# A four-layer graph network: layer 0 by plain scatters into a table sorted by source tile, and one-hot sums

### What does this kernel compute?

```python
edge_index = jnp.stack([src, dst])
h = jnp.maximum(_layernorm(x), 0.0)
x = x + _L0_gnn_ref(h, L0_gnn_weight, L0_gnn_bias, src, dst, edge_weight)
# layer 0:  support = h @ weight
#           msgs = vals[:, None] * support[cols]      (cols = dst, sorted)
#           out = segment_sum(msgs, rows) + bias      (rows = src, in no order)
h = jnp.maximum(_layernorm(x), 0.0)
x = x + _L1_gnn_ref(h, ...)   # 16 relations, summed by dst
x = x + _L2_gnn_ref(h, ...)   # attention, softmax over all edges
x = x + _L3_gnn_ref(h, ...)   # attention, softmax by dst
```

### What does the change do?

`scatter_edges` and `finish_scatter` give way to `sorted_edges`. Each edge's message (one row of 128 in a step, weighted by ScalarE) is written by a plain indirect DMA to a slot of its own, in one of two tables in HBM. The slots of a group of 8 to 14 batches are laid out by the tile of the edge's src, in blocks of 128 slots of one tile; a slot's number is found from counts (DVE one-hots of 50 buckets, products with a matrix of ones and with a triangle). While the next group is scattered, the blocks of the group are read back, one one-hot product per block sums its rows by src, and DVE adds the 128x256 result to `x` of that tile. A group of n batches has n + 6 units of 8 blocks: 152 units in all. The tables have rows of F + H (264) floats, and the parts used first are filled with zeros during layer 0's node stage. The bias is added by GpSimd in that stage. All of the edge stage is straight-line code in place of a loop.

```diff
--- before.py
+++ after.py
-K0 = 4
+GROUPS = (8, 14, 14, 14, 14, 14, 14, 12)
+NBK = NT + 1
+SQ = 280
...
+                    sp.dma_start(bias[:, :], ins["L0_gnn_bias"].partition_broadcast(P)).then_inc(bias_in, 16)
                     sp.wait_ge(zero_set, 1)
-                    for a in t["sums"]:
-                        sp.dma_start(a.rearrange("(t p) f -> p t f", p=P), zero[:, :].unsqueeze(1).to_broadcast([P, NT + 1, F])).then_inc(written[0], 16)
-                    sp.wait_ge(written[0], 16 * K0)
+                    for k, (which, lo, hi) in enumerate(FILLS):
+                        for q in range(lo, hi, 8):
+                            sp.dma_start(t["sorted"][which].rearrange("(p q) f -> p q f", p=P)[:, q:q + 8, :],
+                                         zero.unsqueeze(1).to_broadcast([P, 8, F + H])).then_inc(t["filled"][k], 16)
                 if layer:
...
+            if layer == 0:
+                @block.gpsimd
+                def _(pool):
+                    pool.wait_ge(bias_in, 16)
+                    for i in range(NT):
+                        pool.wait_ge(normed[i % 2], i // 2 + 1)
+                        last = nc.gpsimd.tensor_tensor(t["x"][:, i, :], t["x"][:, i, :], bias[:, :], ALU.add)
+                    last.then_inc(biased, 1)
+                    pool.wait_ge(biased, 1)
...
+def units_of(g):
+    return GROUPS[g] + (NT - 1) // G
...
+FILLS = ((0, 0, G * units_of(0)), (1, 0, G * units_of(1)), (0, G * units_of(0), G * units_of(2)))
...
+        NG, RING, GB = len(GROUPS), 3, max(GROUPS) * G
...
+        for g in range(1, NG):
+            n = GROUPS[g]
+            for r in range(units_of(g - 1)):
+                units_at[first_batch(g) + 1 + r * (n - 1) // units_of(g - 1)].append(first_unit(g - 1) + r)
+            for k in range(n):
+                before = GROUPS[g - 1]
+                counts_at[first_batch(g - 1) + 1 + k * (before - 5) // n].append(first_batch(g) + k)
...
+                def load_unit(u):
+                    g = unit_group[u]
+                    r = u - first_unit(g)
+                    if r == 0:
+                        for par in range(2):
+                            sp.wait_ge(scattered[par], slots_written(par, first_batch(g) + GROUPS[g]))
+                    freed(sp, s["red_done"], (u - RING + 1) * G // 2)
+                    sp.dma_start(back[:, u % RING, :, :], table(g).rearrange("(p q) f -> p q f", p=P)[:, r * G:(r + 1) * G, :]).then_inc(back_in[u % RING], 16)
...
+                def take(b, some):
+                    if 0 in some:
+                        if b >= 2:
+                            act.wait_ge(scattered[b % 2], slots_written(b % 2, b - 1))
+                        act.wait_ge(s["bucketed"], group_of[b] + 1)
+                        k = (b - first_batch(group_of[b])) * G
+                        nc.scalar.copy(sent[:, b % 2, :, F], tag[:, group_of[b] % 2, k:k + G]).then_inc(s["tagged"], 1)
+                    for g in some:
+                        act.wait_ge(s["msg_done"], (b * G + g) // 2 + 1)
+                        weight = t["edges"][:, b * G + g, W0:W0 + 1]
+                        nc.scalar.activation(sent[:, b % 2, g, 0:F], p_msg[g // 2 % 2][:, g % 2 * F:(g % 2 + 1) * F], ACT.Copy,
+                                             scale=weight).then_inc(s["msg_taken"], 1)
...
+                def select(u):
+                    if u % 2 == 0:
+                        return
+                    act.wait_ge(s["local"], u + 1)
+                    freed(act, s["red_done"], (u - 1) * G // 2)
+                    for k in range(G):
+                        last = nc.scalar.activation(S[:, u % 2, k, :], t["col_no"][:, :], ACT.Abs, bias=srcl[:, u % 2, k:k + 1], scale=-1.0)
+                    last.then_inc(s["s_half"], 1)
+                    act.wait_ge(s["s_half"], u // 2 + 1)
+                    nc.scalar.activation(S[:, u % 2, :, :], S[:, u % 2, :, :], ACT.Relu, bias=t["ones"][:, 0:1], scale=-1.0).then_inc(s["s_act"], 1)
...
+                def sorts(out, b):
+                    g = group_of[b]
+                    k = (b - first_batch(g)) * G
+                    return nc.vector.tensor_tensor(out, bucket[:, g % 2, k:k + G].unsqueeze(2).to_broadcast(lanes),
+                                                   p_col[:, 0:NBK].unsqueeze(1).to_broadcast(lanes), ALU.is_equal)
...
+                def place(b):
+                    if b >= NBAT:
+                        return
+                    dve.wait_ge(s["ranked"], b + 1)
+                    dve.wait_ge(s["here_made"], b + 1)
+                    nc.vector.tensor_tensor(chosen[:, :, :], here[:, b % 3, :, :], p_at, ALU.mult).then_inc(s["evaluated"], 1)
+                    dve.wait_ge(s["evaluated"], b + 1)
+                    link(nc.vector.reduce_sum(pos[:, :], chosen[:, :, :], AX.X))
+                    link(nc.vector.tensor_scalar(blk[:, 0, :], pos[:, :], 1.0 / P, 63.5 / P, ALU.mult, ALU.subtract))
+                    link(nc.vector.tensor_scalar_add(blk[:, 0, :], blk[:, 0, :], MAGIC))
+                    link(nc.vector.tensor_scalar_add(blk[:, 0, :], blk[:, 0, :], -MAGIC))
+                    link(nc.vector.scalar_tensor_tensor(blk[:, 1, :], blk[:, 0, :], -float(P), pos[:, :], ALU.mult, ALU.add))
+                    if b >= 4:
+                        dve.wait_ge(scattered[b % 2], slots_written(b % 2, b - 3))
+                    nc.vector.scalar_tensor_tensor(index[:, b % 4, :], blk[:, 1, :], float(SQ), blk[:, 0, :], ALU.mult, ALU.add).then_inc(s["indexed"], 1)
...
+                def localize(u):
+                    g = unit_group[u]
+                    r = (u - first_unit(g)) * G
+                    dve.wait_ge(back_in[u % RING], 16 * (u // RING + 1))
+                    dve.wait_ge(s["tiles_set"], 2 * g + 2)
+                    freed(dve, s["red_done"], (u - 1) * G // 2)
+                    ins_ = nc.vector.tensor_tensor(srcl[:, u % 2, :], back[:, u % RING, :, F], tile_row[:, g % 2, r:r + G], ALU.subtract)
+                    ins_.then_inc(s["local"], 1)
+                    if u % 2 == 0:
+                        dve.wait_ge(s["local"], u + 1)
+                        nc.vector.tensor_tensor(S[:, u % 2, :, :], srcl[:, u % 2, :].unsqueeze(2).to_broadcast(wide),
+                                                p_col.unsqueeze(1).to_broadcast(wide), ALU.is_equal).then_inc(s["s_dve"], 1)
+                def add(u):
+                    g = unit_group[u]
+                    r = (u - first_unit(g)) * G
+                    _, tile = nc.values_load_multi_w_load_instructions(
+                        tile_i[0:1, g % 2, r:r + G], engines=(dve.engine,), min_val=0, max_val=NT - 1,
+                        skip_runtime_bounds_check_because="a block's tile is cut at NT - 1 where it is written")
+                    for k in range(G):
+                        n = u * G + k
+                        dve.wait_ge(s["red_done"], n // 2 + 1)
+                        row = t["x"][:, bass.ds(tile[k], 1), :].rearrange("p a f -> p (a f)")
+                        slot = n % 4
+                        for c in range(2):
+                            cols = slice(c * F // 2, (c + 1) * F // 2)
+                            freed(dve, s["added"], 2 * n + (c - 1))
+                            nc.vector.tensor_tensor(row[:, cols], row[:, cols], p_red[slot // 2][:, slot % 2 * F + c * F // 2:slot % 2 * F + (c + 1) * F // 2],
+                                                    ALU.add).then_inc(s["added"], 1)
+                def unit(u):
+                    g = unit_group[u]
+                    if u == first_unit(g):
+                        localize(u)
+                    if u + 1 < first_unit(g) + units_of(g):
+                        localize(u + 1)
+                    add(u)
...
+                def rank(b):
+                    if b >= NBAT:
+                        return
+                    at_b = here[:, b % 3, :, :].rearrange("p g k -> p (g k)")
+                    if is_first(b):
+                        pe.wait_ge(s["lanes_set"], group_of[b] + 1)
+                        past = lane[:, :, :]
+                    else:
+                        pe.wait_ge(s["carried"], b - group_of[b])
+                        past = carry[:, (b - 1) % 2, :, :]
+                    past = past.rearrange("p g k -> p (g k)")
+                    pe.wait_ge(s["here_made"], b + 1)
+                    if not is_last(b):
+                        nc.tensor.matmul(p_next[:, 0:WID], t["ident"][:, :], past, start=True, stop=False)
+                        nc.tensor.matmul(p_next[:, 0:WID], ones[:, :], at_b, start=False, stop=True).then_inc(s["nexted"], 1)
+                    freed(pe, s["evaluated"], b)
+                    nc.tensor.matmul(p_rank[:, 0:WID], t["ident"][:, :], past, start=True, stop=False)
+                    nc.tensor.matmul(p_rank[:, 0:WID], earlier[:, :], at_b, start=False, stop=True).then_inc(s["ranked"], 1)
...
+                def messages(b, some, tile):
```

(222 more changed lines are left out.)

134 lines of the change are left out of this document (81 added, 53 removed).

### What did one profiled run look like?

One profiled execution on the slowest core, in us unless ns is written; L12 is line 12 of the kernel. 1 busy time (PEld: TensorE's weight loads), 2 busy tenths in 40 slices (PEclk: granted clock), 3 DMA queues, 4 the chain that ended last, 5 costly groups with the idle time before them and its releaser, 6 DMA issues. The chain is left out here.

```text
span 6406.7 us, 88176 instructions
## 1 busy us (share of the span) xinstructions
PE 4185.7 (65%) x13609; PEld 2660.4 (42%) x13610; DVE 3954.2 (62%) x13629; ACT 2033.0 (32%) x5887; POOL 3775.7 (59%) x3386
## 2 busy tenths in 40 slices
PE   1645545545519999789898954666666247777774
PEld 1544444444404444333333333444444125555553
DVE  2444444444452222466666677888888869999998
ACT  0322222222202222000000024555555146767663
POOL 2488888888810000377777724777777027777773
PEclk9877777777759999755555567888887677877777
DMA  5767666766674444333333312444444125555553
GB/s 189 165 103 105 106 102 106 106 102 106 100 203 144 144 144 144 115 101 101 101 101 101 101 56 82 111 112 111 111 111 111 51 87 157 159 157 156 155 158 115
DMA packets 492510, 766.84 MB, mean 120 GB/s; under 512 B 69206, under 2 KB 383980, under 8 KB 492262
## 3 DMA queue, kind: packets, MB, share of 16 engines
q0 software_dynamic: 240736, 445.53, 32.9%
q1 hardware_dynamic: 251606, 319.83, 15.5%
HBM read 505.58 MB, written 265.39 MB: 120 GB/s over the span
## 5 line engine op out<-in xcount | busy, mean ns | idle before, releaser
L964 POOL DMA_INDIRECT a_rows<-head_table,a_index x1664 | 1597.3, 960 | 576.7 <-issue 383.7
L732 POOL DMA_INDIRECT sums<-e_sums,e_index x832 | 1310.4, 1575 | 419.7 <-DMA sums<-e_sums,e_index 173.0
L801 POOL DMA_INDIRECT e_rows<-msg_table,e_index x832 | 830.0, 998 | 1102.9 <-DVE e_index L814 850.8
L1286 PE MATMUL a_psum<-a_rows,a_S 128*128 128x272 f32 (+1 forms) x3328 | 1200.4, 520 | 76.5 <-DVE agg L1183 74.4
L865 PE MATMUL e_psum<-e_rows,e_S 128*128 128x256 f32 x1664 | 972.3, 694 | 140.1 <-DMA e_rows<-msg_table,e_index 101.4
L1286 PEld LDWEIGHTS a_psum<-a_rows,a_S 128*128 128x128 f32 x3328 | 811.6, 259 | 288.8 <-DVE agg L1183 121.0
L694 PE MATMUL e_psm<-e_M,e_S 128*128 128x128 f32 x1664 | 383.9, 424 | 760.6 <-DVE e_unused L671 760.6
L1183 DVE TENSOR_TENSOR agg<-agg,a_psum 128x128 f32 (+2 forms) x3328 | 801.3, 285 | 100.6 <-PE a_psum L1286 68.7
L865 PEld LDWEIGHTS e_psum<-e_rows,e_S 128*128 128x128 f32 x1664 | 409.7, 304 | 702.7 <-DMA e_rows<-msg_table,e_index 347.7
L694 PEld LDWEIGHTS e_psm<-e_M,e_S 128*128 128x128 f32 x1664 | 356.5, 325 | 801.5 <-issue 774.4
L608 PE MATMUL n_pm<-agg,n_hT 128*128 128x512 f32 x1568 | 687.7, 597 | 0.0
(11 more groups left out here) (208 smaller groups left out, 5490.7 us busy)
## 6 DMA issues: line engine op xcount, KB each, us to landing
msg_table<-n_msg SPq DMA_DIRECT2D x49, 2048.0 KB, 7.5
e_srow<-src_step SPq DMA_DIRECT2D x104, 512.0 KB
a_loc_row<-loc_step SPq DMA_DIRECT2D x104, 512.0 KB
a_rows<-head_table,a_index POOLq DMA_INDIRECT x1664
sums<-n_zero SPq DMA_DIRECT2D x4, 6400.0 KB
f_part<-sums SPq DMA_DIRECT2D x28, 896.0 KB
sums<-e_sums,e_index POOLq DMA_INDIRECT x832
e_rows<-msg_table,e_index POOLq DMA_INDIRECT x832, 2.7
```

The source lines that it names most:

```text
L732: nc.gpsimd.indirect_dma_start(t["sums"][k][:, :], bass.IndirectOffsetOnAxis(ap=index[:, u, g:g + 1], axis=0), sums[:, u, g, :], None, com ...
L801: nc.gpsimd.indirect_dma_start(rows[:, u, g, :], None, t["msg_table"][:, :], bass.IndirectOffsetOnAxis(ap=index[:, u, g:g + 1], axis=0)).t ...
L964: nc.gpsimd.indirect_dma_start(rows[:, u, g, 0:F + H], None, t["head_table"][:, :], bass.IndirectOffsetOnAxis(ap=index[:, u, g:g + 1], axi ...
L1286: nc.tensor.matmul(p_sum[g % 4][:, 0:WL], S[:, u, g, :], rows[:, u, g, 0:WL], start=True, stop=True).then_inc(s["sum_done"], 1)
```

### How fast was the old version?

| | |
|---|---|
| time, median of 3 runs | 6409.21 us (6404.43 to 6410.28) |
| the profiled execution, its own time | 6408.53 us |
| its span | 6406.7 us |
| PE (TensorE) busy | 4185.7 us (65%) |
| DVE (VectorE) busy | 3954.2 us (62%) |
| POOL (GpSimd) busy | 3775.7 us (59%) |
| ACT (ScalarE) busy | 2033.0 us (32%) |
| mean DMA rate over the span | 120 GB/s |

### What did the forecast say?

TensorE and DVE, waiting for each other, were to bound layer 0's edge stage at 13.5 us per batch: 1404 us plus 25, 40 and 80, about 1550 in place of 1665; with a few us saved earlier, 6290 us, between 6110 and 6480.

### What happened to the run time?

Run time went up by 7.3%.

The changed kernel takes 6876.44 us (median of 4 runs, 6873.77 to 6884.45), the kernel before beside it 6407.58 us: a ratio of 1.0735, with a 95% interval of 1.0719 to 1.0751. It is slower by 469 us. (The description of the change above has a slip: `split_row` is used in both attention layers, and is now loaded in each.)

What follows compares the result with a forecast made beforehand.

Steps and rivals of the forecast that it cites:

- GpSimd's price of a plain scatter, that of a gather of rows as wide, 10.3 us per batch: Layer 0's scatters: a plain one costs 0.96 us plus 0.3 us of issue, so GpSimd needs 10.3 us per batch, not 15.0.
- TensorE needs 11 us per batch: Layer 0's edge stage: messages and sums take 9.1 us at 0.247 us per instruction, ranks and counts an estimated 2.
- 13.5 us per batch for TensorE and VectorE together: Layer 0's edge stage: TensorE (11 us) and DVE (12 us) wait for each other at every pair of blocks; 1404 us altogether.
- The clock near 0.9, and its fall as the way to a slower kernel: TensorE's clock in the stage: near 0.9; if near 0.7, 16.5 us per batch and near 6600 us; chance of slower 0.21.
- A few us saved ahead of the stage: Before layer 0's edge stage: a few us saved, added to the stage's gain to make about 120 us.
- The 25 us for the first group's counts: Layer 0's edge stage: 25 us for the first group's counts, added to the 1404 us of batches.
- 40 us for the changes of group and 80 for the last 18 units: Layer 0's edge stage: 40 us of bubbles where groups change, 80 us for the last 18 units, which nothing overlaps.

### Why was the prediction wrong?

The forecast was a gain of about 120 us, to 6290 us within 6110 to 6480; the kernel lost 469 us. Of the 586 us between forecast and result some 438 lie between the first scatter and the last, 93 in layer 3, 28 behind the last scatter, and the rest in the later start.

**The main cause.** In layer 0 a batch takes 18.1 us between scatters instead of 15.0, though a scatter costs GpSimd 0.97 us instead of 1.58. The chain through TensorE sets the pace: in program order it has the ranks, half of the messages, the units of sums (the blocks read back, summed by one-hot products), the other half of the messages and the counts, and from 400 to 2100 us it is busy for 13.1 us of a batch and stands idle for 5.7. In 1700 us it waited 189 us for the selection matrix that ScalarE made only after taking the messages, 221 us for VectorE's one-hots of the buckets, made only after the adds, and 84 us for the adds themselves. The same work in another order shows that these waits set the pace, and neither the amount of work nor the transfers: with the matrix made before the messages are taken the kernel took 6643.8 us, with the one-hots made before the adds 6772.0 us, with both 6590.8 us, 286 us under the kernel of the change (6876.4). With the tables also read back a batch earlier, the scatters took another 59 us less. The DMA engines then moved 203 GB/s between the first scatter and the last, where they had moved 166, so they had not been the limit. Without the units, the scatters ran at 10.3 us per batch, and layer 0 ended 907 us earlier.

**Point by point.**

- *GpSimd's price of a plain scatter, that of a gather of rows as wide, 10.3 us per batch:* right. It measured 0.97 us and, with the units left out, 1.29 us from one to the next. But that limit was never reached beside the units.
- *TensorE needs 11 us per batch:* too small by 2. It was busy 13.1 us from 400 to 2100 us. From 1000 to 1400 us (163 scatters, 20.4 batches) the sums alone took 0.29 us per instruction, 135.4 us for 464 of them, where 0.247 had been taken from a dense burst; ranks and counts took 72.5 us, 3.6 per batch, where 2 had been estimated.
- *13.5 us per batch for TensorE and VectorE together:* this is the step that failed. It gave all waiting between the two 2.5 us over TensorE's 11, for their handing over at every pair of blocks, and ScalarE had no term. Measured were 13.1 us busy and 5.7 us of waits. VectorE, forecast at 12 us and busy 9.6 us of a batch (871.76 / 90.5), was far from its limit and still late each time, since what TensorE needed next stood behind adds that themselves waited for TensorE. The order of each engine's program was not followed through one batch. A batch took 18.8 us from 400 to 2100 us, 5.3 more than forecast; over the whole, the first batches having no units beside them, the scatters took 1882 us where 1404 and 40 had been forecast, 438 more.
- *The clock near 0.9, and its fall as the way to a slower kernel:* the clock was right, 0.88. The slower kernel came by waits instead. When the waits shrank the clock rose: between the first scatter and the last, with the same products, it was 0.88 in the kernel of the change, 0.95 with both moves and 0.96 with the earlier read-back too, and TensorE's busy time fell from 1309.7 to 1183.2 and 1150.2 us. So the waits cost here more than their own length.
- *A few us saved ahead of the stage:* wrong. The first scatter starts at 273.6 us instead of 229.0. The fills are 40 transfers of 1,056 KB in place of four of 6,400 KB, 42 MB for 26, and SyncE was still issuing them until 249.8 us, while VectorE stood idle for 40.3 us; only then the stage starts. (The 25 us for the first group's counts were right: 23.8 us from there to the first scatter.)
- *40 us for the changes of group and 80 for the last 18 units:* the second was 28 too few: from the last scatter to layer 1 it was 108.4 us. The changes of group were not measured alone.
- *No term for the other layers:* they lost 93 us, all in layer 3. The straight-line stage put much code ahead of it (from the first scatter to layer 1, q14 loaded 0.78 MB of instructions, where it was 0.04 MB before), and the loop of layer 3 came to lie where each round loads its code anew: 44 packets in 400 us in place of none, and a stop of up to 4.8 us of VectorE in each round. With 56 memsets ahead of the loop, and nothing else, the kernel took 6788.6 us and the packets were gone. The Trainium skill, "Runtime: NRT & Kernel Launch", section "Instruction fetch mechanics", states that a taken branch to a place outside the window that is held forces a fetch before the engine can go on; the trace agrees, with such loads (42 KB in a round) and such a stop in each round. By what rule the place decides is open: one shift was tried. Layer 2's loop loads its code anew in the kernel before too (49 packets from 4400 to 4800 us), and the layer took as long in both (1338.9 us before, 1334.1 after).

**Would the idea pay with the waits gone?** With both moves, the read-back a batch earlier and the code shifted the kernel took 6442.8 us, 0.4% more than the kernel before. A batch took 14.8 us, against 15.0 before, TensorE being busy for 11.1 of them (1150.2 / 104). The later start (275.6 us in place of 229.0) and the longer tail (108 us from the last scatter to layer 1, in place of 97) were still there, and cost 58 us where the scatters had gained 26. How much of the waiting left in that kernel could be moved away as well was not tried.

### What carries over to other kernels?

When a change gives one engine two jobs of one loop, don't stop at adding up busy times: write down each engine's program order for one round, and follow what each item waits for. An item that another engine needs first must not stand behind one that waits for that engine; two such places cost here 286 of 469 us, and moving them took no work away. Count ScalarE and the read-back among the items too. And after adding much straight-line code, look at the instruction queue's packets in the loops behind it: here they told of 96 us of layer 3.

### What did the runs show of the hardware that was not expected?

- A plain indirect scatter of 128 rows of 1,056 B costs GpSimd 0.97 us, the accumulating one of 1,024 B 1.54 us (medians of 832 each), and between two of them lie 0.30 us of issue (187.3 us over 615 in the kernel without units, 79.3 over 260 in the kernel before).
- Layer 3, its computation unchanged, was slower by its place alone: 1421.8 us over 104 batches, and 1325.5 us with 56 one-element memsets ahead of it.
- TensorE's granted clock in the stage rose as its waits were taken away, with the same products: from the first scatter to the last 0.88 in the kernel after, 0.92 with the matrix early, 0.95 with both moves, and 0.96 with the read-back earlier too.
